# A second copy of the edge one-hots, written by ScalarE, as TensorE's weights in the last edge stage of a four-layer graph network

### What does this kernel compute?

```python
xi = x[edge_src]
xj = x[edge_dst]
msg = edge_vals[:, None] * xi * xj / (D + E_ * xi + H * xj)
f = f + jax.ops.segment_sum(msg, edge_src, num_segments=n)
```

### What does the change do?

In the Reaction stage ScalarE writes a second copy `ohe_p` of each unit's one-hots, bf16 and chunk by chunk, behind its two roundings. TensorE takes its weights from that copy and waits for it. VectorE's wait before it writes `ohe_b` again is for that copy of the unit two back, no longer for the matmuls.

```diff
+        ohe_p = lay_rea([2, UCH, P], BF16)
         recs_b = lay([2, NCH], BF16)
...
                     pe.wait_ge(S("rest_made"), 3 * u)
-                    pe.wait_ge(S("ohe_made"), n + 1)
+                    pe.wait_ge(S("ohe_widened"), n + 1)
                     for c in range(UCH):
-                        mm = pe.matmul(sums3[:, bass.ds(to[c], 3 * CH)], ohe_b[:, n % 2, :, c], msg[:, (u - 1) % 2, c, :],
+                        mm = pe.matmul(sums3[:, bass.ds(to[c], 3 * CH)], ohe_p[:, (u - 1) % 2, c, :], msg[:, (u - 1) % 2, c, :],
                                        start=False, stop=False, skip_group_check=True)
...
                 for k in range(2):
                     act.wait_ge(S("rest_made"), 3 * u + k + 1)
                     a.copy(msg[:, u % 2, :, k * CH:(k + 1) * CH], react[:, 1, :, :]).then_inc(S("part_rounded"), 1)
+                act.wait_ge(S("ohe_made"), 2 * UNITS + u + 1)
+                a.copy(ohe_p[:, u % 2, :, :], ohe_b[:, u % 2, :, :].rearrange("p e c -> p c e")).then_inc(S("ohe_widened"), 1)
...
                 done(v.tensor_tensor(t1, t1, part[0], ALU.subtract), "rest_made", 3 * u + 2)
-                dve.wait_ge(S("unit_summed"), n - 1)
+                if u >= 2:
+                    dve.wait_ge(S("ohe_widened"), n - 1)
                 edge_rows(n, u, recs_b[:, 0, :])
```

### What did one profiled run look like?

One profiled execution on the slowest core, in us unless ns is written; L12 is line 12 of the kernel. 1 busy time (PEld: TensorE's weight loads), 2 busy tenths in 40 slices (PEclk: granted clock), 3 DMA queues, 4 the chain that ended last, 5 costly groups with the idle time before them and its releaser, 6 DMA issues.

```text
span 6227.9 us, 79202 instructions
## 1 busy us (share of the span) xinstructions
PE 4099.9 (66%) x24589; PEld 2748.5 (44%) x24589; DVE 4948.9 (79%) x7870; ACT 2436.9 (39%) x3724; POOL 2107.3 (34%) x1922
## 2 busy tenths in 40 slices
PE   2633333336776888888888855549998999766665
PEld 1422222223334333333333322228887888755555
DVE  8577777774433999999999988988884777499998
ACT  1167777782111233323333221226664666411111
POOL 3677777720001555555555545620000000000000
PEclk6555555557885888888888877779997999755555
DMA  1111111120000111111111111126552222133332
GB/s 40 29 47 29 27 28 27 30 71 2 1 1 12 45 47 47 43 47 47 47 46 44 46 28 27 27 79 176 177 179 76 90 90 92 57 127 129 134 128 95
DMA packets 202993, 391.54 MB, mean 63 GB/s; under 512 B 72643, under 2 KB 117334, under 8 KB 202095
## 3 DMA queue, kind: packets, MB, share of 16 engines
q1 hardware_dynamic: 140895, 364.98, 18.2%
q0 software_dynamic: 61712, 21.50, 2.9%
HBM read 267.74 MB, written 125.06 MB: 63 GB/s over the span
## 4 chain that ended last, share of the span: by engine, by line
PE 39%; DVE 27%; issue 18%; POOL 12%; ACT 3%; DMA 1%; DVEq 0%; SPq 0%; ACTq 0%; POOLq 0%
POOL sorted_d L658 12%; PE ps L1057 10%; PE ps L1027 8%; DVE arena L1725 5%; PE ps L857 5%; PE ps L917 4%; PE ps L1094 3%; PE ps L1003 3%; DVE arena L1747 2%; DVE arena L1736 2%; DVE arena L1597 2%; DVE arena L1754 2%; PE ps L790 1%; DVE arena L1763 1%; DVE arena L1737 1%
## 5 line engine op out<-in xcount | busy, mean ns | idle before, releaser
L668 POOL DMA_INDIRECT arena<-h_tab,arena x808 | 888.8, 1100 | 1364.4 <-DMA h_tab<-nodes 682.4
L917 PE MATMUL ps<-arena,ident 128*128 128x512 f32 x1616 | 910.9, 713 | 108.4 <-DVE arena L1754 108.4
L658 POOL DMA_INDIRECT sorted_d<-arena x808 | 861.1, 1066 | 303.3 <-issue 255.4
L1307 ACT CAST arena<-arena 128x2560 f32<-128x2560 bf16 x150 | 725.5, 4837 | 420.9 <-DVE arena L1866 420.9
L1057 PE MATMUL ps<-arena 128*128 128x128 f32 x6000 | 785.0, 288 | 9.2 <-issue 1.6
L1027 PE MATMUL ps<-arena 128*128 x6000 | 550.1, 205 | 290.7 <-issue 232.5
L1057 PEld LDWEIGHTS ps<-arena 128*128 128x128 f32 x6000 | 730.5, 200 | 23.8 <-issue 13.8
L1597 DVE TENSOR_TENSOR arena<-arena,ps 128x128 f32 x1500 | 429.1, 286 | 246.3 <-PE ps L828 81.0
L1027 PEld LDWEIGHTS ps<-arena 128*128 128x128 bf16 x6000 | 431.5, 105 | 422.8 <-issue 332.2
L1725 DVE TENSOR_TENSOR arena<-ps,arena 128x1024 f32<-128x1024 f32 (+1 forms) x504 | 574.1, 1187 | 32.1 <-PE ps L898 16.7
L828 PE MATMUL ps<-arena 128*128 128x128 bf16 x1500 | 229.0, 308 | 504.2 <-DVE arena L1576 441.7
(11 more groups left out here) (378 smaller groups left out, 6616.1 us busy)
## 6 DMA issues: line engine op xcount, KB each, us to landing
arena<-rows_d SPq DMA_DIRECT2D x150, 640.0 KB, 5.1
arena<-onehots_d SPq DMA_DIRECT2D x150, 640.0 KB, 3.9
onehots_d<-arena SPq DMA_DIRECT2D x75, 640.0 KB
comb_d<-arena SPq DMA_DIRECT2D x101, 384.0 KB, 2.8
feat_d<-nodes SPq DMA_DIRECT2D x101, 200.0 KB
arena<-feat_d SPq DMA_DIRECT2D x101, 200.0 KB
arena<-h_tab,arena POOLq DMA_INDIRECT x983, 2.7
sorted_d<-arena POOLq DMA_INDIRECT x808
```

The source lines that it names most:

```text
L658: g.indirect_dma_start(sorted_d, bass.IndirectOffsetOnAxis(idx[:, c:c + 1], axis=0), rec[:, s, t, :], None).then_inc(S(f"scattered{t % 2}" ...
L668: g.indirect_dma_start(hsrc[:, t % 3, s, :], None, h_tab[0], bass.IndirectOffsetOnAxis(from_i[:, c:c + 1], axis=0)).then_inc(S(f"hsrc_in{t ...
L917: mm = pe.matmul(ps[:, 4, :], ident[:, :], terms[:, t % 2, slot, :], start=slot == 0, stop=slot == SLOTS - 1)
L1307: a.copy(ohe[:, n % 2, :, :], ohe_b[:, n % 2, :, :].rearrange("p e c -> p c e")).then_inc(S("ohe_widened"), 1)
```

### What were the times without the change?

| | |
|---|---|
| median of 3 runs | 6230.41 us (6229.76 to 6232.16) |
| profiled execution, its own time | 6229.83 us |
| its span in the trace | 6227.9 us |
| busy share of the span | PE 66%, PE weight load 44%, DVE 79%, ACT 39%, POOL 34% |
| Reaction stage | about 5455 to 6228 us of the span |

### What was expected?

The prediction took VectorE's work to set the Reaction stage's period, with ScalarE's new copy delaying it. Idle time of 5.06 us against 0.64 adds 4.4 us per unit, times 75 plus 332 us: 6562 us, range 6480 to 6595.

### Did it help?

New time over old: 1.0519, so slower.

The changed kernel takes 6554.1 us (6552.49 to 6554.94, 4 runs) against 6230.5 us: ratio 1.0519, 95% interval 1.05 to 1.0537, plus 323.6 us. The first three layers take what they took; L1308 of the changed kernel, the relational layer's copy, still takes 4836 ns. The Reaction stage starts at nearly the same time (its first addition at 5455.6 us of the span, 5454.3 before), so all but 1.2 us of the difference lies in it.

The account below looks back on a forecast made before the run.

Parts of the forecast that it names:

- ScalarE's spare time: Reaction stage: ScalarE, busy 132 of 773 us, has room on average, but not between L1866 and the next row copies.
- the copy's place: ScalarE's order, Reaction stage: new copy stands ahead of the next unit's row copies, for which VectorE waits at L1936.
- VectorE's work sets the period: Reaction stage, 75 units of 10.3 us: VectorE is busy 707 of 773 us, so its work sets the period.
- The size of the copy: ScalarE's new one-hot copy: taken as 4.84 us, from L1307, same tile and order but float32 output.
- Its doubt: ScalarE's new copy: a bf16 write at half L1307's time would leave about plus 150 us, 6380 us, still slower.
- The hand-over: Between the new copy's end and VectorE's L1936: row copy and its hand-over take 0.53 us.
- plus 4.4 us per unit: VectorE ahead of L1936: idle time becomes 5.06 us against 0.64, times 75 plus 332 us.
- TensorE's gain of 0.8 us per unit: TensorE's scatter: 20 weight loads at 105 ns contiguous against 146 ns strided save 0.8 us per unit, off the path.
- The rival of 6170 us: Reaction stage: TensorE's queue sets the period, ScalarE's copy hidden, 0.8 us per unit back; faster by over 0.2%: chance 0.02.

### Why was the prediction right, and where it was not?

The forecast was 6562 us in a range of 6480 to 6595; 6554.1 us was measured, against 6230.5 before. The main cause is the one it named: ScalarE's new copy of the one-hots, 4.70 us long, stands in ScalarE's order between the one-hots of a unit and the row copies of the next, and VectorE, which needs those row copies to begin its next unit, waits for them. A unit is 2560 edges, and the stage has 75. With the row copies first and nobody reading the copy, the same 75 copies cost nothing (6229.1 us). VectorE's idle time ahead of its first addition rose from 47.8 to 364.4 us, which is 316.6 of the 323.6 us. The cost per unit is thus 4.2 us. Another 4.5 us are at the very end, where the last scatter waits for the last copy (VectorE's final wait for the sums is 5.21 us, 0.74 before), and 1.2 us were there when the stage began.

- **ScalarE's spare time does not help, because of the copy's place.** Held. ScalarE is busy for only 470 of 1095 us after the change, and the stage still grew. With the copy made at the same place but read by nobody the kernel took 6555.3 us, so TensorE's 420 us of waiting for it cost nothing but the 4.5 us at the end. With that unread copy made in its source's order, 2.33 us long instead of 4.82, the kernel took 6371.7 us: nearly one microsecond per unit for each microsecond of copy.
- **VectorE's work sets the period.** True of the changed kernel, not of the kernel before. There a unit took 10.19 us in the mean, and one in which VectorE did not wait 9.79. TensorE's own loop of gather, scatter and the issue time between them fills the 10.19 us: it waited for another engine 4 times in 75 units, while VectorE's wait at the start of a unit, 0.64 us, was in the main for TensorE's gather by way of ScalarE's copy. The forecast's sum did not suffer, as it only took the difference between VectorE's idle times, 5.06 against 0.64 us. With the long copy in it, the loop of VectorE and ScalarE became the longer one, at 14.48 us.
- **The size of the copy.** The forecast took 4.84 us from the relational layer's copy, which reads the same tile in the same order into float32; 4.70 us was measured. Its doubt, that writing bf16 could halve this, was aimed at the wrong side: the same copy into bf16 took 4.70 to 4.87 us in four kernels, on both sides of the 4.84 us into float32, while reading in order instead of at a stride of 40 bytes halves it to 2.33 us. The Trainium skill's "SBUF — State Buffer", "Door 1: The DMA port swizzle", says that accesses of which each goes to another 16-byte line pay a penalty; the trace agrees, with 2.33 us in order and 4.70 to 4.87 us at 40 bytes. The Trainium skill's "ScalarE: Activation LUTs", "What ACT_TABLE_LOAD costs", gives 186 ns plus 0.833 ns an element for an activation with immediate scale and bias, which makes an estimate of 2.32 us for 2560 elements; the trace agrees for the copy in order alone.
- **The hand-over.** 5.06 us of idle time per unit was forecast, 4.76 stands in the timeline (4.86 in the mean of all units): 0.14 us are the copy, and 0.10 us that the row copy starts right behind it, so that 0.43 us pass from the copy's end to VectorE's start instead of the 0.53 us before. Of the forecast's plus 4.4 us per unit 4.2 came (316.6 / 75). This term was 15 us too high, and the 4.5 us at the end and the 1.2 us at the start, which the forecast did not have, made up for part of it: the sum was 8 us high.
- **The step that failed: TensorE's gain of 0.8 us per unit**, from 20 weight loads that are each 0.04 us shorter. The forecast called it off the path, and in the changed kernel it is; but it isn't there at all. Weight loads fell from 146 to 104 ns, and yet a unit's 20 scatter matmuls start 0.131 us apart either way. With contiguous weights and no copy at all the kernel took 6228.5 us, ratio 0.9999 (0.9989 to 1.0009). The rival of 6170 us had one of its two conditions, a period set by TensorE's queue, in the kernel before, but it had no gain to bring back. The Trainium skill's "TensorE: Matmul & The Clock Gate", "Step-by-step: what each phase is for", says that the next weights load while a matmul runs; the trace agrees in that 20 loads of 146 ns, 2.92 us end to end, and 20 matmuls fit into 2.75 us. What sets the 0.131 us was not found.
- **What the forecast's reasoning leaves out: a second loop behind the first.** By "the copy's place" alone, moving the row copies ahead of the one-hot copy should bring back all of the loss. The kernel still took 6532.8 us. TensorE works in its program's order too: its next gather stands behind the scatter that reads the copy, and ScalarE's copy now stands behind row copies that wait for a gather. Row copy 0.43, one-hot copy 4.74, scatter 2.7, issue 2.6 and the next gather 3.7 make, with the hand-overs between the engines, some 14.3 us; a unit took 14.26 us in the mean, just under the 14.48 of the changed kernel. With TensorE on the old tile as well, the kernel took 6229.1 us, ratio 0.9999 (0.999 to 1.0009), which also shows that the copies slow nobody by their traffic.

### What carries over to other kernels?

An engine with two thirds of its time idle can still be full at one point: before giving it work, find what in its order stands behind the new instruction, who waits for that, and how long that one can go without it; here VectorE had 0.39 us of work left, against a copy of 4.7 us. Then walk each other loop that the new tile closes, as moving the work out of one wait may only show the next. Do not take the busiest engine for the one that sets the period: VectorE was busy for 707 of 773 us, and still it waited for TensorE, whose loop was full by the time between its instructions. The largest idle time need not be the costly one either. And a shorter weight load need not make a shorter block of matmuls, so test the layout alone, without paying for it, before building the copy.

### What did the runs show of the hardware?

- A ScalarE copy of 128x2560 bf16 took 2.33 us in order and 4.70 us reading every 20th element (40 bytes); with the same read and a float32 output it took 4.84 us.
- The same strided copy took 4.70 us in the changed kernel and 4.74 us with the row copies first, where TensorE stood idle beside it, but 4.82 us (copy ahead of the row copies) and 4.87 us (behind them) in the two runs with an unread copy, where TensorE scattered from the strided tile at the same time. Whether it is the shared tile or TensorE's activity was not tried.
- A weight load of 128x128 bf16 took 104 ns with contiguous columns and 146 ns at a stride of 40 bytes, at a granted clock of 0.50 (1.2 GHz); the matmul's recorded mean followed it, 219 and 260 ns, though the time for 20 of them did not: one started every 0.131 us in both, so such a mean is no price per matmul.
- TensorE's issue time between scatter and gather was 2.7 to 2.8 us in three units of four and 2.0 to 2.1 us in the fourth, with 1.2 us more between gather and scatter; the profile shows no releaser for it. Together they are over a third of a unit of the kernel before. In the source, registers are filled with the matmuls' addresses at both places; that this is what takes the time was not tried.
